# The first batches of an adaLN block: row weights in halves, the keys and values of batch 0 ahead of its queries

### What does this kernel compute?

```python
mod = (silu(c) @ wmod).reshape(16, 6, 1, 256)        # c: 16 x 256, wmod: 256 x 1536
sa, ca, ga, sb, cb, gb = (mod[:, i] for i in range(6))
ga, gb = (sign(g) * maximum(abs(g), 0.25) for g in (ga, gb))
h = layernorm(x) * (1 + ca) + sa
q, k, v = split(rms(h) @ w_qkv.T)
w = exp(rms(k))
y = sigmoid(rms(q)) * cumsum(w * v) / (cumsum(w) + 1e-6)   # cumsum over the tokens
u, g = split(y @ w_swiglu.T)                         # 2 x 1024 wide
x = x + ga * (h + u * silu(g) @ w_out.T)
h = layernorm(x) * (1 + cb) + sb
out = x + gb * (((silu(h @ w_gate.T) * (h @ w_up.T)) @ w_down.T))
```

### Which lines change?

The row weights for batch 0 are loaded by halves, one ahead of its x and one behind it, and are repeated over the partitions for batch 0 alone, in 256 columns instead of 512. The rows of all batches are computed at once after that, copied out by VectorE, and batch 1's rows are picked from them by one more matmul (`second`). Batch 0's keys and values come first, then the gate features, then its queries, into a bank of their own. The second `all_rows` goes behind S(0, 1). GpSimd's splits no longer wait for `y_ready` and the second `ww_sum`, and the order of every engine in the fill is new.

```diff
-WARMUP = 8
+WARMUP = 7
...
-        c_rep = junk[:, :, :].rearrange("p k (e m) -> p k e m", e=2)
+        c_rep = junk[:, :, 0:P]
+        second = gb_out[0:NBATCH, P:2 * P]
...
+        rep_ps = [up_ps[0], up_ps[1]]
+        q_ps, rows_ps = acc_o, acc_d
...
             sp.dma_start(c_sb[:, :, :], cT_dram).then_inc(c_loaded, 16)
-            load_wrow(0)
+            load_wrow_half(0)
             load_x(at(0))
-            chunks(0, 1, 2, 3, 4)
+            load_wrow_half(1)
+            chunks(0, 1, 2)
             load_x(at(1))
-            chunks(5)
             sp.dma_start(wgate, wmod_dram[2]).then_inc(wgate_loaded, 16)
-            chunks(6, 7, 8)
-            sp.wait_ge(h_done, TPB)
+            chunks(3, 4, 5, 6, 7, 8)
+            sp.wait_ge(mod_ps, 1)
+            sp.dma_start(wrow, wmod_dram[1]).then_inc(wrow_loaded, 16)
+            chunks(9, 10)
+            store_rows(0)
             load_x(at(2))
-            chunks(9)
-            sp.wait_ge(mod_ps, 1)
-            load_wrow(1)
-            chunks(10, 11)
-            store_rows(0)
+            chunks(11)
             load_x_again(0)
...
             ln1_scale(0)
-            pool.wait_ge(h_done, TPB)
+            rms_scale(at(0))
+            qk_scale_first(1, rk_ready)
+            ln1_scale(1)
             split(3, 4)
-            ln1_scale(1)
-            rms_scale(at(0))
-            split(5)
-            qk_scale_first(1, rk_ready)
-            split(6)
             qk_scale_first(0, rqk_ready)
             kv_first()
+            split(5)
             rms_scale(at(1))
+            split(6)
+            qk_scale(1)
+            split(7, 8, 9)
+            low(s_step(0, 0), 0)
+            split(10)
             ln1_scale(2)
-            pool.wait_ge(y_ready, 1)
-            split(7)
-            qk_scale(1)
-            split(8)
-            pool.wait_ge(ww_sum, 2)
-            split(9, 10)
-            low(s_step(0, 0), 0)
             split(11)
             low(s_step(0, 1), 1)
             split(12, 13)
...
-                rows = (rows1, rows2)[e]
-                se.wait_ge(rep_ps, e + 1)
-                se.activation(rows[:, D:2 * D], up_ps[e][:, D:2 * D], ACT.Copy, scale=0.5,
-                              bias=1.0).then_inc(rep_ready, 1)
-                se.activation(rows[:, 0:D], up_ps[e][:, 0:D], ACT.Copy, scale=0.5).then_inc(rep_ready, 1)
+                se.wait_ge(rep_made, e + 1)
+                se.activation(rows1[:, half(1 - e)], rep_ps[e][:, 0:D], ACT.Copy, scale=0.5,
+                              bias=1.0 - e).then_inc(rep_ready, 1)
...
+            def squares_first(s):
+                for t in range(TPB):
+                    if s:
+                        src = up_ps[t][:, half(1)]
+                        se.wait_ge(k_ps, t + 1)
+                        se.wait_ge(hsq_ready, TPB)
+                    else:
+                        src = q_ps[:, half(t)]
+                        se.wait_ge(qk_ps, TPB)
+                        se.wait_ge(sq_done, TPB)
+                    se.activation(junk[:, t, :], src, ACT.Square,
+                                  accum_out=qk_sq[:, t, s:s + 1]).then_inc(sq_done, 1)
...
             se.activation(c_th[:, :, :], c_sb[:, :, :], ACT.Tanh, scale=0.5).then_inc(cth_ready, 1)
-            split(0)
             rep_part(0)
-            split(1, 2)
+            rep_part(1)
+            split(0, 1, 2)
             hT_hi_part(at(0))
+            h_squares(at(0))
             split(3)
-            rep_part(1)
+            squares_first(1)
             split(4)
-            h_squares(at(0))
-            rows_part(0)
-            split(5)
-            qk_squares(at(0), 0, 0)
-            split(6)
-            h_squares(at(1), [0])
-            qk_squares(at(0), 1, 1, (1, 0))
-            hT_hi_part(at(1))
             exp_first()
             ww_hi_first()
+            hT_hi_part(at(1))
+            squares_first(0)
+            split(5)
+            kv_first()
             tanh_q_first()
-            h_squares(at(1), [1])
-            kv_first()
-            rms_prep(at(1))
-            rows_part(1)
+            gate_first()
+            h_squares(at(1))
             qk_part(at(1), 0, 0)
-            split(7)
-            qk_squares(at(1), 1, 1, (0,))
+            split(6)
             yT_hi_first()
             v_out_part(at(1), 0, 0)
-            qk_squares(at(1), 1, 1, (1,))
-            qk_out_part(at(1), 1, 1)
+            qk_part(at(1), 1, 1)
             v_out_part(at(1), 1, 1)
-            split(8)
+            split(7)
             exp_part(at(1))
             tanh_s(0, 0)
+            split(8)
             split(9)
             gate_out_part()
             ww_hi_part(at(1))
             split(10)
             tanh_s(0, 1)
+            rows_part()
             high(s_step(0, 0), 0)
             split(11)
...
+            def rows_first():
+                ve.wait_ge(mod_ps, 1)
+                for k in range(2):
+                    ve.tensor_scalar(rows_sb[0][:, half(k)], acc_o[0:NBATCH, half(k)], 0.5, float(k),
+                                     ALU.mult, ALU.add).then_inc(row_step, 1)
...
             ln1_stats(at(0))
-            split(0)
-            ln1_h(at(0), rows1)
-            split(1, 2)
+            ln1_scaled(at(0), rows1)
+            ln1_shifted(at(0), rows1)
+            split(0, 1)
             hT_lo_part(at(0))
-            ln1_stats(at(1))
+            split(2)
+            rows_first()
             rms_prep(at(0))
-            ln1_h(at(1), rows2)
-            ln1_bn(at(2))
-            qk_args_first()
-            ln1_var(at(2))
+            ln1_bn(at(1))
+            qk_args_first(1)
+            ln1_var(at(1))
+            ln1_scaled(at(1), rows_ps)
+            wv_first()
+            ln1_shifted(at(1), rows_ps)
+            ww_lo_first()
             hT_lo_part(at(1))
-            wv_first()
-            ww_lo_first()
+            qk_args_first(0)
             ww_sum_part(at(0))
             y_first()
+            rms_prep(at(1))
+            ln1_bn(at(2))
             yT_lo_first()
             gate_sign()
+            ln1_var(at(2))
+            gate_rows()
             qk_args(at(1))
-            gate_rows()
             wv_part(at(1))
             ww_sum_part(at(1))
...
+            def Q_first(q_alone):
+                dst = {1: [up_ps[t][:, half(1)] for t in range(TPB)], 2: [gt_ps[t][:, half(0)] for t in range(TPB)],
+                       0: [q_ps[:, half(t)] for t in range(TPB)]}
+                def terms(part, t, tokens, weights, fs, start=False, stop=False):
+                    for f in fs:
+                        c = QKV0 + (f * 3 + part) * D
+                        last = pe.matmul(dst[part][t], tokens[:, f, t * P:(t + 1) * P], weights[:, c:c + D],
+                                         start=start and f == 0, stop=stop and f == KD - 1)
+                    return last
+                if q_alone:
+                    pe.wait_ge(row_step, 2)
+                    for t in range(TPB):
+                        terms(0, t, hT_hi, w_hi, range(KD), start=True)
+                        terms(0, t, hT_lo, w_hi, range(KD))
+                        terms(0, t, hT_hi, w_lo, range(KD), stop=True).then_inc(qk_ps, 1)
+                    return
+                pe.wait_ge(hThi_ready, 1)
+                pe.wait_ge(rep_ready, 2)
+                pe.wait_ge(whi_ready, NCH_QKV)
+                pe.wait_ge(wlo_ready, 2)
+                for t in range(TPB):
+                    terms(1, t, hT_hi, w_hi, range(KD), start=True)
+                    terms(1, t, hT_hi, w_lo, [0])
+                pe.wait_ge(hTlo_ready, 1)
+                for t in range(TPB):
+                    terms(1, t, hT_lo, w_hi, range(KD))
+                for t in range(TPB):
+                    terms(2, t, hT_hi, w_hi, range(KD), start=True)
+                pe.wait_ge(wlo_ready, NCH_QKV)
+                for t in range(TPB):
+                    terms(1, t, hT_hi, w_lo, [1], stop=True).then_inc(k_ps, 1)
+                for t in range(TPB):
+                    terms(2, t, hT_lo, w_hi, range(KD))
+                    terms(2, t, hT_hi, w_lo, range(KD), stop=True).then_inc(v_ps, 1)
+                pe.wait_ge(row_step, 2)
+                pe.matmul(rows_ps[:, :], second, rows_sb[0], start=True, stop=True).then_inc(rows_made, 1)
...
             pe.wait_ge(crep_ready, KD)
-            pe.wait_ge(wrow_loaded[0], 16)
-            for e in range(2):
-                for k in range(KD):
-                    m = pe.matmul(up_ps[e][:, :], c_rep[:, k, e, :], wrow[:, k, :], start=k == 0, stop=k == KD - 1)
-                m.then_inc(rep_ps, 1)
-            pe.wait_ge(cst_ready, 1)
+            for k in range(KD):
+                pe.wait_ge(wrow_half[k], 16)
+                for e in range(2):
+                    m = pe.matmul(rep_ps[e][:, 0:D], c_rep[:, k, :], wrow[:, k, half(1 - e)],
+                                  start=k == 0, stop=k == KD - 1)
+                    if k == KD - 1:
```

(113 more changed lines are left out.)

### Where does the old version spend its time?

One profiled execution on the slowest core, in us unless ns is written; L12 is line 12 of the kernel. 1 busy time (PEld: TensorE's weight loads), 2 busy tenths in 40 slices (PEclk: granted clock), 3 DMA queues, 4 the chain that ended last, 5 costly groups with the idle time before them and its releaser, 6 DMA issues.

```text
span 644.6 us, 14257 instructions
## 1 busy us (share of the span) xinstructions
PE 637.5 (99%) x5117; PEld 619.2 (96%) x5117; DVE 515.4 (80%) x940; ACT 297.4 (46%) x687; POOL 305.7 (47%) x264
## 2 busy tenths in 40 slices
PE   8899999999999999999999999999999999999998
PEld 5799999999999999999999999999999999999997
DVE  6898888779787778878879786888878878586465
ACT  6866654353534525354353634435354353533222
POOL 4786854453545444354543535444354543434320
PEclk9999999999999999999999999999999999999999
DMA  8455023242312424132242312424132242213100
GB/s 318 159 152 140 1 63 104 74 125 63 94 47 84 106 74 118 32 101 67 74 122 73 97 38 74 111 73 122 39 100 57 57 106 57 60 32 74 43 22 21
DMA packets 48713, 54.34 MB, mean 84 GB/s; under 512 B 5568, under 2 KB 29952, under 8 KB 48672
## 3 DMA queue, kind: packets, MB, share of 16 engines
q1 hardware_dynamic: 48528, 53.74, 30.0%
q10 hardware_dynamic: 144, 0.13, 0.1%
HBM read 39.34 MB, written 14.52 MB: 84 GB/s over the span
## 4 chain that ended last, share of the span: by engine, by line
PE 95%; DVE 2%; POOL 1%; ACT 1%; issue 1%; POOLq 0%; DVEq 0%; ACTq 0%
PE bank L1517 18%; PE bank L1518 18%; PE bank L1519 18%; PE bank L1542 9%; PE bank L1543 9%; PE bank L1544 9%; PE bank L1620 3%; PE bank L1622 3%; PE bank L1621 3%; POOL a_lo L551 1%; PE bank L1737 1%; PE bank L1742 1%; PE bank L1600 1%; POOL w_lo L346 1%; DVE den L1252 1%
## 5 line engine op out<-in xcount | busy, mean ns | idle before, releaser
L551 POOL TENSOR_TENSOR a_lo<-act,a_hi 128x512 fp32r<-128x512 f32 x123 | 166.4, 1353 | 219.9 <-ACT a_hi L728 218.3
L728 ACT ACTIVATE a_hi<-act 128x512 fp32r<-128x512 f32 x127 | 80.2, 631 | 220.0 <-DVE act L1067 219.9
L1517 PE MATMUL bank<-yT_hi,w_hi 128*128 128x256 f32 x512 | 143.4, 280 | 1.1 <-DVE yT_lo L1215 1.1
L1518 PE MATMUL bank<-h2T_lo,w_hi 128*128 128x256 f32 x512 | 143.4, 280 | 0.0
L1519 PE MATMUL bank<-h2T_hi,w_lo 128*128 128x256 f32 x512 | 143.1, 279 | 0.0
L1517 PE MATMUL bank<-h2T_hi,w_hi 128*128 128x256 f32 x512 | 143.1, 279 | 0.0
L1518 PE MATMUL bank<-yT_lo,w_hi 128*128 128x256 f32 x512 | 142.9, 279 | 0.0
L1519 PE MATMUL bank<-yT_hi,w_lo 128*128 128x256 f32 x512 | 142.8, 279 | 0.0
L1542 PE MATMUL bank<-w_hi,a_hi 128*128 128x256 f32 x496 | 139.4, 281 | 0.3 <-POOL a_lo L551 0.2
L1543 PE MATMUL bank<-w_lo,a_hi 128*128 128x256 f32 x496 | 139.5, 281 | 0.0
L1544 PE MATMUL bank<-w_hi,a_lo 128*128 128x256 f32 x496 | 139.4, 281 | 0.0
(11 more groups left out here) (163 smaller groups left out, 1046.1 us busy)
## 6 DMA issues: line engine op xcount, KB each, us to landing
rows<-mod_rows SPq DMA_DIRECT2D x30, 256.0 KB, 3.8
stage<-weights SPq DMA_DIRECT2D x27, 256.0 KB, 5.0
h_blocks_dram<-stage SPq DMA_DIRECT2D x104, 64.0 KB, 1.8
stage<-h_blocks_dram SPq DMA_DIRECT2D x26, 256.0 KB, 3.2
hx<-x SPq DMA_DIRECT2D x16, 256.0 KB, 4.1
x_again<-x SPq DMA_DIRECT2D x16, 256.0 KB, 3.9
out<-x SPq DMA_DIRECT2D x15, 256.0 KB, 2.1
y_blocks_dram<-stage SPq DMA_DIRECT2D x52, 64.0 KB, 1.8
```

The source lines that it names most:

```text
L551: pool.tensor_tensor(a_lo[:, s, :], act[:, s % NACT, :], a_hi[:, s, :].bitcast(F32), ALU.subtract).then_inc(alo_ready, 1)
L728: se.activation(a_hi[:, s, :], act[:, s % NACT, :], ACT.Copy).then_inc(ahi_ready, 1)
L1517: pe.matmul(out, w_hi[:, c:c + P], hi, start=k == 0, stop=False)
L1518: pe.matmul(out, w_hi[:, c:c + P], lo, start=False, stop=False)
```

### How long did it take before?

| What | Value |
|---|---|
| Time, median of 3 (lowest to highest) | 648.45 us (648.37 to 648.77) |
| Profiled execution, its own time | 646.36 us |
| Its span in the profile | 644.6 us |
| TensorE matmul busy | 637.5 us (99%) |
| VectorE, ScalarE, GpSimd busy | 515.4, 297.4, 305.7 us |
| TensorE busy from 60 to 640 us | 579.89 of 580 us |
| TensorE busy in 24 to 28 and 28 to 32 us | 3.25 and 3.49 of 4 us |
| Mean granted TensorE clock | 0.999 |

### What happened to the run time?

Run time went up by 0.67%.

The kernel became slower: 651.67 us (651.17 to 654.28) against 648.45 us, a ratio of 1.0067 with a 95% interval of 1.0048 to 1.0085. The forecast was 647.9 us. The profiled execution took 651.22 us with a span of 649.5 us, 4.9 us above the span of before. The times of before lie at two levels, near 646.5 and 648.5 us, and both of its profiled executions fell on the lower one; the difference of the medians is therefore smaller than that of the profiles.

The account below looks back on a forecast made before the run. TensorE was taken to bound the kernel: S(0, 0) 2.0 us earlier, less 1.89 us for postponed rows, plus 0.26 us of covered wait and perhaps 0.2 us of gaps, gained 0.6 us: 647.9 us, 646.6 to 649.2 us in 8 of 10.

Parts of the forecast that it names:

- Start of S(0, 0): Where TensorE's dense work begins: near 26.5 us instead of 28.51 us, 2.0 us earlier.
- Rows postponed behind S(0, 1): On TensorE, the second pass over all rows is not removed but goes behind S(0, 1), costing 1.89 us.
- Wait ahead of the token sums of batch 1: On TensorE, a wait of 0.26 us that the postponed rows cover, counted as a gain.
- Everything behind the start of these sums: On TensorE, later small gaps would shrink, a gain of perhaps 0.2 us.
- the divisor: On VectorE, expected at about 20.3 us instead of 22.29 us.
- the products of batch 0: On TensorE, to begin about 1.7 us earlier, at 10.4 us, through earlier row weights and one warm-up less.
- the 6.22 us from the divisor to S(0, 0): The chain on VectorE's reciprocals, from 22.29 to 28.51 us before, taken as unchanged.
- The strongest other way named in the prediction: VectorE's shift of h stretched beside GpSimd's splits, divisor near 22.3 us, rows paid in full: about 649.9 us; slower had 0.08.

Follow-up runs that it names:

- a second mend: Changed kernel with ScalarE's copy of the rows later, GpSimd's scale of batch 1 ahead of split 5 and VectorE's batch 2 statistics behind y's low halves: 650.11 us.
- all mends: Changed kernel with both order edits, splits 5 and 6 in earlier idle time, split 10 and batch 2's scale ahead of GpSimd's first low part: 647.98 us, ratio 1.0013.

### Why was the prediction wrong?

- **The main cause: the postponed rows were not earned back on TensorE, and behind them GpSimd's low parts came late; each is half of the loss.** The forecast was a sum over TensorE's path. Term by term, in us against the kernel before, with the changed kernel's profile:

| Term | Forecast | Measured |
|---|---|---|
| Start of S(0, 0) | -2.0 | -0.58 |
| Lower clock in S(0, 0) | not in the sum | +1.5 |
| Rows postponed behind S(0, 1) | +1.89 | +1.82 |
| Wait ahead of the token sums of batch 1 | -0.26 | -0.26 |
| Everything behind the start of these sums | -0.2 | +2.44 |
| Sum | -0.6 | +4.9 |

- **The term with the largest error: the small gaps behind the token sums were counted as a gain of 0.2 us and became a loss of 2.44 us.** TensorE shows it as three waits of 1.05, 0.53 and 0.58 us, since GpSimd's second low part of an activation started at 43.02 us instead of 38.52 us. From the divisor to that start it took 16.23 us before and 22.57 us in the changed kernel. Some 3.3 to 3.5 us of the difference are GpSimd's own work: with ScalarE's copy of the rows two high parts later GpSimd no longer stood waiting, and it still took 19.55 us, and 19.76 us with a second mend. Split 10 and a small scale, which the change had put between the two low parts, make 1.9 us of that. With GpSimd's splits 5 and 6 put back into idle time ahead of y, and split 10 and that scale ahead of the first low part, it took 17.71 us. TensorE's token sums started at the same 36.38 us as without this edit, the waits shrank from 1.95 to 0.46 us, and the kernel fell from 650.11 to 647.98 us. Without any of the mends it took 652.42 us. The kernel before took 647.29 us beside the last of these runs.
- **The rest of GpSimd's lateness came by way of ScalarE.** ScalarE's copy of the postponed rows stood in its program ahead of the first high part and waited 2.63 us for TensorE; GpSimd waited 3.19 us for that high part. With the copy two high parts later the kernel took 650.29 us. With GpSimd's scale of batch 1 ahead of split 5 and VectorE's statistics of batch 2 behind the low halves of y, which serves the start of S(0, 0), it took 650.24 us. Both together gave 650.11 us: the waits behind the token sums came back with 0.85, 0.53 and 0.57 us, as GpSimd's own work was now what made them. GpSimd alone does not set the pace of the changed kernel: in the five profiles that have the rows behind S(0, 1) and the copy ahead of the high part, the second low part came 5.80 to 5.83 us behind the start of TensorE's token sums, wherever that start lay between 34.98 and 39.35 us.
- **The start of S(0, 0) was forecast at 26.5 us and came at 27.93 us.** The times up to the divisor came out: the products of batch 0 began at 10.10 us (10.4 forecast) and the divisor stood at 20.45 us (20.3 forecast). The step that failed here was that the 6.22 us from the divisor to S(0, 0) would not change; they became 7.48 us. S(0, 0) needs two things: the low halves of y and a bank that ScalarE's copy of batch 1's v frees. Split 5 held up both: the scale for the copy stood behind it, and VectorE's `ms`, ahead of the low halves, ended at 26.22 us, just behind the end of the split at 26.20 us. Moving VectorE's work alone left the wait at 2.66 us; moving the scale ahead of the split as well cut it from 2.36 to 1.26 us. The Trainium skill, "SBUF — State Buffer", section "SBUF: two separate sides", says of VectorE (in a two-port mode, or with two SBUF inputs against a GpSimd operation that reads SBUF) and GpSimd that whichever starts first holds their shared port pair for its whole instruction. The rows agree with that: `ms` took 0.16 us in the four profiles where no split ran beside it, and 1.23 to 1.25 us in the five where one did, ending within 0.03 us of the split.
- **The postponed rows cost what was forecast,** 1.82 us between the starts at 35.39 and 37.21 us. With S(0, 0) only 0.58 us earlier they were not earned back. With the rows put into the gap ahead of S(0, 0) instead, the kernel took 649.9 us: from S(0, 0) to the token sums it took 6.46 instead of 9.28 us, but GpSimd's second low part was still late (42.52 us), so paying the rows in idle time alone did not bring the kernel back.
- **The clock was left out of the sum.** TensorE was busy for 0.86 us from 24 to 28 us, and then from 29.0 to 32.4 us ran at the lower of its two levels; some sixteen products at 213 instead of 117 ns are 1.5 us on its path. With the gap filled by eight products the fall was not there, but in that execution one came at 16.0 to 22.9 us, and the time, 651.41 us, can't be told from that of the changed kernel. The late waits do not hide a fall: with the scale of batch 1 ahead of split 5, the two executions at full clock took 648.97 and 648.46 us, the three at 0.997 took 650.11 to 650.26 us, and the profile of a full-clock one had late waits as long as the changed kernel's. Like against like, at 0.997, the changed kernel (median 651.31 us) was 2.85 us above the kernel before (648.46 us), and with all mends (647.96 us) 0.5 us below it. That grouping was made after the runs, and why the clock also falls ahead of the gap in most of the variants' profiles is open. The Trainium skill, "TensorE: Matmul & The Clock Gate", section "What's actually happening", describes a gate that is closed by default and opened by activity; the fall behind the gap agrees with that. The falls that began between 16.0 and 17.8 us, with TensorE busy throughout the us before, show that a gap is not the only occasion.
- **The strongest other way named in the prediction was the right side with the wrong mechanism.** It had VectorE's shift of h stretched beside GpSimd's splits and the divisor at 22.3 us; the shift took 0.87 us, and the divisor was early, at 20.45 us.

### What carries over to other kernels?

When a fill is compressed for the busiest engine, list what each helper engine has to do in the compressed stretch and how much idle time it has left there: work that leaves a helper's early idle time comes due when the dense work needs that helper, and work put between two of its urgent pieces delays the second. A queue executes in written order, so a copy that waits for a product just postponed holds up everything behind it; move both. A consumer that needs two things gains nothing until both are early, and mends of one late chain need not add up. Times that lie at two levels are best compared level by level, with the granted clock of each execution beside them.

### What did the runs show of the hardware?

- A VectorE operation on 128x2 elements took 1.23 to 1.25 us beside a GpSimd split in five profiles and ended within 0.03 us of it; in four profiles with no split beside it it took 0.16 us. That is not a matter of its size.
- The clock can fall without a gap on TensorE: in six of the seven variants' profiles the granted clock was 0.50 for 3.4 us or longer from 16.0 to 17.8 us on, during the gate features or right behind them. Their 16 records of 16 columns count as 1.96 us busy at full clock. No run changed these products, so that they are the cause is not shown. It was at full there in both profiles of the changed kernel and in both of the kernel before, and in the run with full clock throughout.
- One program's times can lie at two levels that differ in the mean granted clock: 0.997 at 648.46 us, 0.999 or 1.000 at 646.6 us (medians of 25 and 32 executions of the kernel before).
- The product that repeats the rows, eight records, took 2.39 us in one execution of the changed kernel and 3.42 us in two of the variants, with the granted clock shown as 1.00 in both. One record took 0.38 us in the median there and 0.63 us here. Why is open.
